# A two-layer graph kernel: preparation and first node pass reordered with evacuations on ScalarE, second node pass written out as a pipeline, lists in bf16

**Profiler page.** How to read it: one execution, slowest core, us unless ns; L and a number is a source line. 1 busy time by engine, 2 the same in 40 slices (tenths; PEclk the granted TensorE clock), 3 DMA queues, 4 the chain that set the end, 5 groups by cost and what they waited for, 6 DMA issues and landing times. The chain is left out here.

```text
span 2092.7 us, 51609 instructions
## 1 busy us (share of the span) xinstructions
PE 1712.9 (82%) x12757; PEld 1446.8 (69%) x12757; DVE 1548.4 (74%) x4361; ACT 1099.6 (53%) x2410; POOL 1422.5 (68%) x1449
## 2 busy tenths in 40 slices
PE   2868888888887888788788876737899899999888
PEld 1436766666666666667667654527898898989888
DVE  8637777777777777777777746635787887878787
ACT  0324434444444434344344412326898898888887
POOL 3437777777777777777777733446777777777775
PEclk7558889999999989999999976768999999999999
DMA  1344444444444454445444413656565666666563
GB/s 43 113 132 135 133 130 133 134 130 136 133 136 140 131 133 133 130 134 135 127 135 140 132 36 51 76 54 164 163 170 162 167 167 165 168 162 168 159 178 98
DMA packets 221742, 275.48 MB, mean 132 GB/s; under 512 B 73478, under 2 KB 173260, under 8 KB 221700
## 3 DMA queue, kind: packets, MB, share of 16 engines
q1 hardware_dynamic: 165157, 176.73, 31.2%
q0 software_dynamic: 43424, 90.09, 16.7%
q10 hardware_dynamic: 13120, 8.19, 1.2%
HBM read 256.56 MB, written 18.31 MB: 131 GB/s over the span
## 5 line engine op out<-in xcount | busy, mean ns | idle before, releaser
L596 POOL DMA_INDIRECT e_gathered<-p_table,e_idx x832 | 801.8, 964 | 288.8 <-issue 265.4
L1367 POOL DMA_INDIRECT all_hT<-w_table,e_idx x525 | 499.2, 951 | 179.8 <-issue 152.9
L1403 PE MATMUL ps<-all_hT,all_h 128*125 128x129 f32 x3300 | 415.3, 281 | 43.9 <-DVE all_h L1501 43.4
L1403 PEld LDWEIGHTS ps<-all_hT,all_h 128*125 128x125 f32 x3300 | 393.2, 193 | 60.0 <-DVE all_h L1501 55.7
L1501 DVE SCALAR_TENSOR_TENSOR all_h<-all_iota,late_at_node,ps 128x250 f32<-128x250 f32 x800 | 325.2, 471 | 105.6 <-ACT ps L1447 104.0
L697 ACT ACTIVATE e_silu<-e_z 128x512 f32<-128x512 f32 x208 | 130.9, 629 | 513.8 <-DVE e_z L723 513.8
L608 PE MATMUL ps<-e_one,e_silu 128*128 128x42 f32 x1664 | 231.9, 291 | 174.5 <-ACT e_silu L697 127.2
L608 PEld LDWEIGHTS ps<-e_one,e_silu 128*128 128x128 f32 x1664 | 209.0, 197 | 210.1 <-ACT e_silu L697 154.1
L654 PEld LDWEIGHTS ps<-all_w,e_attr 128*128 128x128 f32 x1664 | 309.9, 219 | 63.9 <-DMA e_attr<-in_attrT 15.7
L654 PE MATMUL ps<-all_w,e_attr 128*128 128x128 f32 x1664 | 333.0, 324 | 15.5 <-DMA e_window<-q_split 15.5
L1436 ACT ACTIVATE all_aggT<-e_s_src,all_hT 128x250 f32<-128x250 f32 x725 | 295.6, 490 | 50.6 <-DMA all_hT<-w_table,e_idx 44.6
(11 more groups left out here) (248 smaller groups left out, 2248.4 us busy)
## 6 DMA issues: line engine op xcount, KB each, us to landing
e_attr<-in_attrT SPq DMA_DIRECT2D x104, 512.0 KB
all_h<-w_table SPq DMA_DIRECT2D x150, 198.0 KB
e_window<-w_table SPq DMA_DIRECT2D x150, 198.0 KB
e_rel<-edge_rows SPq DMA_DIRECT2D x104, 252.0 KB
e_gathered<-p_table,e_idx POOLq DMA_INDIRECT x832
all_hT<-w_table,e_idx POOLq DMA_INDIRECT x525
e_window<-q_split SPq DMA_DIRECT2D x208, 31.5 KB
n_x<-in_x SPq DMA_DIRECT2D x20, 320.0 KB
```

The costliest lines, as they stand in the source:

```text
L596: pool.indirect_dma_start(b.gathered[u][:, j * H:(j + 1) * H], None, d.p_table[:, :], bass.IndirectOffsetOnAxis(ap=b.idx[u][:, j:j + 1], a ...
L1367: pool.indirect_dma_start(b.rows[a][:, t * WT:(t + 1) * WT], None, d.w_table[:, :], bass.IndirectOffsetOnAxis(ap=b.idx[a][:, t:t + 1], axi ...
L1403: ins = pe.matmul(sums_ps[u][:, h, :], b.hot[a % 2][:, t * BN + h * BH:t * BN + (h + 1) * BH], b.rows[a][:, t * WT:t * WT + AW], start=(a ...
```

**Starting point.**

| | before |
|---|---|
| median of 3 runs | 2096.76 us (2094.11 to 2101.68) |
| the profiled execution's own time | 2094.59 us |
| its span in the profile | 2092.7 us |
| mean granted TensorE clock | 0.883 |
| busy: PE / PEld / DVE / ACT / POOL | 82% / 69% / 74% / 53% / 68% |
| first ACT instruction of `node_pass_one` | 46.25 us |
| first ACT instruction of `edges_one` | 147.72 us |
| first PE instruction of `node_pass_two` | 1235.02 us |
| first ACT instruction of `edges_two` | 1407.98 us |

**Computes.**

```python
h = relu(layernorm(x))
# layer 0
m     = silu(concat([h[src], h[dst], edge_attr]) @ W1 + b1) @ W2 + b2
agg   = segment_sum(m, dst)
h_new = silu(concat([h, agg]) @ U1 + ub1) @ U2 + ub2
x     = x + layernorm(h + h_new) * gamma + beta
h = relu(layernorm(x))
# layer 1
Wh    = h @ W
score = Wh[src] @ a_src + Wh[dst] @ a_dst
e     = exp(-leaky_relu(score, 0.2))
x     = x + elu(segment_sum(e * Wh[dst], src) / segment_sum(e, src))
```

**Modification.** In `prepare` the copies from PSUM (evacuations) go from DVE to ACT, the casts and transposes of the source and destination indices are ordered so that each starts when its own load has landed, the zero fills of `aggT`, `degree` and `lists` become DMAs from a tile of zeros on ACT's queue, started once all of `x` has been loaded, and the ten loads of `x` are issued here, into the buffer `m.h`. `node_pass_one` is written out chunk by chunk without a loop, works in place in `m.h` and `m.hT` (POOL's copy of `hT` goes), and issues its stores on SP. The lists are held in bf16, so the two casts of POOL go and the split's matrix products are in bf16. The check of the slots moves from the end of `edges_one` into `node_pass_two`, where the judgement comes after the chunks. `node_pass_two` is written out as a pipeline over thirteen steps: in one step the engines work on up to four different chunks, ACT instead of DVE applies the first norm, buffers are two to four deep, and the column stored to `s_row` is turned into a row by PE and ACT before its store. In the new code `stats`, `mean`, `variance` and `shift` are the steps of a layer norm on DVE, as in `norm_measure` before; `root` is POOL's power.

The diff, cut to its core:

```diff
-def prepare(nc, d, m, ps):
+def prepare(nc, d, m, ps, sm):
...
+            for k in range(NC):
+                sp.dma_start(tiles(m.h[:, k * CW:(k + 1) * CW]), chunk_rows(d.x, k)).then_inc(sm.x_in[k], 16)
...
-            pool.memset(m.aggT[:, :], 0.0).then_inc(s.sums_zeroed, 1)
-            pool.memset(m.degree[:, :], 0.0).then_inc(s.sums_zeroed, 1)
-            pool.memset(m.lists[:, :], 0.0).then_inc(s.sums_zeroed, 1)
...
+            def turn(q, col):
+                for half in range(2):
+                    act.wait_ge(s.tr_ps, 2 * q + half + 1)
+                    act.activation(grouped(col, half), turned(q, half), ACT.Copy).then_inc(s.tr_evac, 1)
+            def keep(out, got, sem):
+                act.activation(out, got, ACT.Copy).then_inc(sem, 1)
+            turn(0, m.src_c)
+            turn(1, m.dst_c)
...
+            act.wait_ge(s.zeros_ready, 1)
+            act.wait_ge(sm.x_in[NC - 1], 16)
+            act.dma_start(tiles(m.aggT[:, :]), over_tiles(m.zeros[:, 0:H], [P, NT, H])).then_inc(sm.zeroed, 16)
+            act.dma_start(tiles(m.degree[:, :]), over_tiles(m.zeros[0:2, 0:H], [2, NT, H])).then_inc(sm.zeroed, 16)
+            act.dma_start(tiles(m.lists[:, :].bitcast(F32)), over_tiles(m.zeros[0:3 * NB, 0:H], [3 * NB, LC // 2 // H, H])).then_inc(sm.zeroed, 16)
+            act.wait_ge(s.first_used, 9)
...
-            for q, col in enumerate((m.src_c, m.dst_c, m.rel_c)):
-                dve.wait_ge(s.tr_ps, 2 * q + 2)
-                for half in range(2):
-                    got = ps[:, 2 * q + half, 0:HS * G].rearrange("p (j g) -> p j g", g=G)
-                    ins = dve.tensor_copy(col[:, :].rearrange("p (g j) -> p j g", j=SUB)[:, half * HS:(half + 1) * HS, :], got)
-                    ins.then_inc(s.tr_evac, 1)
-            dve.wait_ge(s.tr_evac, 6)
...
-def node_pass_one(nc, d, m, ps):
+def node_pass_one(nc, d, m, ps, sm):
...
+            for k in range(NC):
+                u = k % 2
+                wait(sp, s.p_moved, k + 1)
+                sp.dma_start(chunk_rows(d.p_table, k), tiles(b.p[u][:, :])).then_inc(s.p_out[u], 16)
+                wait(sp, s.low, k + 1)
+                sp.dma_start(chunk_rows(d.q_split, k), tiles(b.qs[u][:, :], 3 * H)).then_inc(s.qs_out[u], 16)
...
+            for k in range(-3, NC):
+                if k + 3 < NC:
+                    stats(k + 3)
+                if 0 <= k + 2 < NC:
+                    apply(k + 2)
+                if k + 3 < NC:
+                    mean(k + 3)
+                    variance(k + 3)
+                if k > 0:
+                    low(k - 1)
+                if k >= 0:
+                    rest(k)
+            low(NC - 1)
+            dve.wait_ge(sm.zeroed, 48)
...
+            for k in range(-2, NC):
+                if 0 <= k + 1 < NC:
+                    move(k + 1)
+                if k > 0:
+                    mid(k - 1)
+                if k + 2 < NC:
+                    positive(k + 2)
+                if k >= 0:
+                    p_and_high(k)
+            mid(NC - 1)
...
+            for k in range(-2, NC):
+                if k >= 0:
+                    products(k)
+                if k + 2 < NC:
+                    transposes(k + 2)
...
-        step = Chain(dve, s.inside)
-        step.did(dve.tensor_reduce(b.most[:, :], m.slots[:, :], X, ALU.max))
-        step.did(dve.tensor_reduce(b.least[:, :], m.slots[:, :], X, ALU.min))
...
-                sp.dma_start(chunk_rows(d.s_row, k), tiles(b.ws[u][:, :], WT)[:, :, SS:SS + 1], allow_slow_non_contiguous=True).then_inc(s.ws_out[u], 16)
...
+            def store_rows(k):
+                wait(sp, s.row_moved, k + 1)
+                sp.dma_start(rows(d.s_row, k * CW, CW).rearrange("(t p) o -> t (p o)", p=P), b.row[k % 2][:, :]).then_inc(s.row_out[k % 2], 16)
                 wait(sp, s.scaled, k + 1)
+                sp.dma_start(chunk_rows(d.w_table[1:], k), tiles(b.ws[k % 3][:, :], WT)).then_inc(s.ws_out[k % 3], 16)
...
+            def turn_row(k):
+                wait(pe, s.wh_moved, 2 * (k + 1))
+                pe.transpose(row_ps, tiles(b.ws[k % 3][:, :], WT)[:, :, SS], m.ident[:, :]).then_inc(s.row_ps, 1)
...
-                pe.wait_ge(s.judged, 1)
-            hidden(0, 0, 0)
-            hidden(0, 0, 1)
-            split()
-            judge()
-            turn_pairs(pe, turn)
...
+            for k in range(-2, NC + 3):
+                if there(k - 3):
+                    project(k - 3)
+                if there(k + 2):
+                    hidden(k + 2)
+                if k == -2:
+                    split()
+                if there(k - 2):
+                    transposes(k - 2)
+                if there(k + 1):
+                    update(k + 1)
+                if there(k - 3):
+                    turn_row(k - 3)
+                if k == NC:
+                    judge()
+            agree()
...
+            def apply(k):
+                wait(act, sa.shifted, k + 1)
+                for t in range(CT):
+                    y = b.y[k % 2][:, t * H:(t + 1) * H]
+                    act.activation(y, y, ACT.Identity, bias=b.shift_a[k % 2][:, t:t + 1], scale=na.inv[k % 2][:, t:t + 1]).then_inc(s.normed, 1)
...
+            for k in range(-2, NC + 3):
+                if there(k - 1):
+                    apply(k - 1)
+                if there(k - 3):
+                    move_rows(k - 3)
+                if there(k - 2):
+                    norm(k - 2)
+                if there(k + 2):
+                    hidden(k + 2)
+                if there(k - 2):
+                    move(k - 2)
+                if there(k - 3):
+                    move_row(k - 3)
...
-            pool.tensor_copy(l.lists[:, :], m.lists[:, :]).then_inc(s.copied, 1)
-            pool.tensor_copy(l.join[:, :], m.join[:, :]).then_inc(s.copied, 1)
...
+            for k in range(0, NC + 3):
+                if there(k - 2):
+                    root(sb, nb, k - 2, s.relued, CT * (k - 3))
+                if there(k + 1):
+                    bias(k + 1)
+                if there(k):
+                    root(sa, na, k, s.normed, CT * (k - 1))
+                if there(k - 3):
+                    scale(k - 3)
...
+            for k in range(0, NC + 2):
+                if there(k):
+                    new_rows(k)
+                    wait(dve, s.y_ready, k + 1)
+                    stats(sa, na, k, b.y[k % 2][:, :])
+                if there(k - 2):
+                    shift(sb, nb, k - 2, b.shift_b, s.relued, CT * (k - 3))
+                if there(k):
+                    mean(sa, na, k)
+                    variance(sa, na, k)
+                if there(k - 1):
+                    gamma(k - 1)
+                    residual(k - 1)
+                if there(k):
+                    shift(sa, na, k, b.shift_a, s.normed, CT * (k - 1))
+                if there(k - 1):
+                    wait(dve, s.x1_ready, k)
+                    stats(sb, nb, k - 1, b.x1[(k - 1) % 3][:, :])
+                    mean(sb, nb, k - 1)
+                    variance(sb, nb, k - 1)
+                if k == 0:
+                    firsts()
+                    slots_inside()
             judge()
...
...
-        m = buffers(nc, ctx, "all", h=([P, ROWS], F32), hT=([P, ROWS], F32), aggT=([P, ROWS], F32), degree=([2, ROWS], F32), lists=([3 * NB, LC], F32),
+        m = buffers(nc, ctx, "all", h=([P, ROWS], F32), hT=([P, ROWS], F32), aggT=([P, ROWS], F32), degree=([2, ROWS], F32), lists=([3 * NB, LC], BF16),
```

More of the change, by code:

```diff
@@ L223, in _ @@
             own.then(dve.tensor_copy(m.iota_p[:, :], b.iota_p_i[:, :]))
[L224 to L236, removed]
+            dve.tensor_scalar(m.ident[:, :], m.iota_n[:, :], m.iota_p[:, :], None, ALU.is_equal).then_inc(s.ident, 1)
             own.did(dve.tensor_scalar(m.iota_250[:, :], b.iota_n_i[:, 0:BN], 1.0, None, ALU.add))
@@ L279, in _ @@
             own.did(dve.scalar_tensor_tensor(vals[:, :, 2], m.dst_c[:, :], 1.0, b.part_c[:, :], ALU.add, ALU.subtract))
[L281 to L302, removed]
+            dve.wait_ge(s.b1_moved, 1)
             own.then(dve.tensor_copy(b.b1_high[:, :], b.b1[:, :]))
@@ L407, in node_pass_one, with x_of, hT_of @@
         block = ctx.enter_context(nc.Block())
+        def x_of(k):
+            return m.h[:, k * CW:(k + 1) * CW]
+        def hT_of(k):
+            return m.hT[:, k * CW:(k + 1) * CW]
         @block.sync
         def _(sp):
-            def load(k, u):
-                wait(sp, s.normed, CT * (k - 1))
-                sp.dma_start(tiles(b.x[u][:, :]), chunk_rows(d.x, k)).then_inc(s.x_in[u], 16)
-            def turn(i):
-                if not (isinstance(i, int) and i == NC // 2 - 1):
-                    for u in range(2):
-                        load(2 * i + u + 2, u)
-            load(0, 0)
-            load(1, 1)
-            turn_pairs(sp, turn)
+            for k in range(NC):
[4 more added lines that the diff above has]
```

(174 more changed lines are left out.)

485 lines of the change are left out of this document (226 added, 259 removed).

**Outcome.** Faster: a run takes 4.4% less time than it did.

| | before | after |
|---|---|---|
| median | 2099.22 us (4 runs, 2094.11 to 2104.51) | 2007.37 us (4 runs, 2002.06 to 2013.93) |
| ratio after / before | | 0.9564 (95%: 0.9524 to 0.9604) |
| the profiled execution's own time | 2094.59 us | 2005.29 us |
| its span in the profile | 2092.7 us | 2003.5 us |
| mean granted TensorE clock | 0.883 | 0.917 |

The account below looks back on a forecast made before the run. The prediction took PE to bound the first node pass and the engine-to-engine chain to add to PE's time in the second. Its terms, 10 + 14 + 27 + 8 + 5 = 64 us, gave 2096.8 to 2033 us, range 2004 to 2062.

Parts of the forecast that it names:

- Preparation: Before the first node pass: fills leave POOL, copies leave DVE, the load of all of x becomes the bound; 10 us saved.
- First node pass: From 46.25 to 147.72 us: written out, PE hardly waits and its clock should rise; 7 us a chunk, 14 us saved.
- Second node pass, pace: First to tenth update: the pipeline breaks the engine-to-engine chain, DVE hands ACT one norm; 9.5 us a chunk, 27 us saved.
- Judgement and split before the first update: Start of the second node pass: the judgement no longer stands before the first update, the split gets cheaper; 8 us saved.
- End of the second node pass: Between the last update and the next stage, 34.4 us: the scattered store of single elements goes; 5 us saved.
- Edge stages: The two edge stages, outside which the change acts: they should stay as they are, 0 us.
- The way to a slower kernel: Both node passes: PE stays at its lower clock, DMA fills hold back stores and first pass's end; about 2105 us, chance 0.05.

**Why the direction was right and the sum too small.**

The main cause of the 92 us is order, in two places. In the second node pass the engines now work on different chunks at the same time, and a chunk takes 7.6 us instead of 12.5 us; with only VectorE and GpSimd put back into the old order, chunk after chunk, the kernel took 2044.4 us instead of 2007.4 us and 12.6 us a chunk. In the first node pass TensorE no longer stops between two sets of transposes, so that it stays at its faster level, 2.4 GHz, once it has reached it; with TensorE alone put back into pairs of chunks the kernel took 2029.7 us. In both places the order acts twice, by the waits that it removes and by TensorE's clock, which rises when they are gone.

That the time fell into the range is in part luck. The four gains that came about were all forecast too small, by 37 us together in the two traces; the end of the second node pass and the edge stages took 12 us of that back.

- **Preparation, 10 us forecast, 12.0 measured.** The size was nearly right, by luck, for the bound was only half right. The prediction said that the load of all of x would bound the stage, and had no term for issuing the fills as DMAs. The load did hold back the fills, which ACT starts only when all of x has landed, at 20.4 us; but what then holds the stage to 34.25 us is ACT issuing them (10.83 us for one), while DVE was done at 26.0 us. With the fills back on POOL the next stage began at 38.7 us, 7.5 us sooner than in the kernel before and 4.5 us later than in the changed one.
- **First node pass, 14 us forecast, 27.6 measured.** The mechanism was right, a clock that rises when PE hardly waits; the term was mis-sized: 7 us a chunk were forecast, 5.3 us measured, against 8.0 us before. The 7 us lie between what a chunk costs PE at the slower level, 8.0 us, and at the faster, 4.5 us. PE's row of two products went from 1.22 us to 0.70 us after the second chunk and stayed there. With the transposes in pairs again PE waited 2.04 us, the row went back to 1.22 us, and the pace to 8.1 us; 20.3 of the 25.5 us that came back were PE's busy time. How much is gained also depends on when the faster level comes: with the same order of this stage it took 71.3 to 79.1 us in four traces, 73.9 us in the one counted here.
- **Second node pass, pace, 27 us forecast, 43.8 measured.** Again the mechanism was right and the size short: 9.5 us a chunk forecast, 7.64 measured. The forecast set the pace close to PE's cost of 10.1 us a chunk at a granted clock of 0.74; the clock rose to 0.95 here, and PE was busy 25.39 of 30 us at the new pace, 6.5 us a chunk. Overlap alone could not have reached 7.6 us, with PE at 10.1. One part of the step was wrong: that handing the first norm from DVE to ACT would help. With the norm back on DVE, in the new order, the kernel took 2004.8 us, no difference. DVE was then busy 29.14 of 30 us and set a pace of 8.2 us in the steady part; without the norm the pace is 7.6 us, held by PE as its waits read, which are only 0.5 us a chunk, and over all ten chunks the two come to 7.84 and 7.74 us.
- **Judgement and split before the first update, 8 us forecast, 12.9 measured.** The kernel before with bf16 lists alone was 7.9 us faster and had its first update 7.9 us sooner; the remaining 5.0 us fit the moved judgement, less the second chunk's products, which now come before the first update; that part was not run by itself.
- **End of the second node pass, 5 us saved forecast, 2.6 us lost.** The scattered store did go: from the last store's issue to the next stage it is 5.4 us instead of 11.75 us. But the pipeline must be drained: from the last addition to the last store it is 29.3 us instead of 21.2 us, since each engine takes the last chunk only at its turn in three more steps: PE projects the last three chunks at 1287.9, 1296.0 and 1303.8 us, about 8 us apart. The prediction had no term for it. The lines are these, of the kernel before and then after:

```profile
1375.03 0.82 DVE L1220 TENSOR_TENSOR n_y<-ps,all_h 128x640 f32<-128x640 f32 x1 [1.29 <-PE ps L1084]
...
1396.23 0.53 SPq L1047 DMA_DIRECT2D s_row<-n_ws  x1
```

```profile
1280.50 0.82 DVE L1236 TENSOR_TENSOR n_y<-ps,all_h 128x640 f32<-128x640 f32 x1 [1.18 <-PE ps L1059]
...
1309.77 0.37 SPq L1025 DMA_DIRECT2D w_table<-n_ws  x1
```

- **Edge stages, no change forecast, 4.5 us lost in the two traces.** The first of them became 0.9 us longer although the check of the slots, 3.0 us at its end, has left it. The second took 684.7 us in the trace of the kernel before and 688.1 to 689.8 us in all six traces with bf16 lists, so its 3.6 us may belong to them. Both are within the scatter of the runs (2002 to 2014 us for the changed kernel), and the cause stays open.
- **The way to a slower kernel** was that PE would stay at the slower level and the DMA fills would hold back the stores. Neither happened: the rows of 0.70 us and the granted clock of 0.95 show the first, and the first node pass ended 8.7 us after its last copy of `p`, not later than before (9.2 us).

The Trainium skill, "TensorE: Matmul & The Clock Gate", section "A second HAM failure mode: psum-queue depth-cycling", describes, for a kernel in bf16, TensorE idling so often for short times between groups of matmuls that its clock swings between the two levels. This case, in fp32, agrees in kind: where PE stood still for about 2 us between its sets of transposes, the same two products went from 1.22 to 0.70 us and back to 1.22, once in a trace, and once those waits were gone they took 0.70 us from 61.8 us to the last product.

**What to carry to other kernels.**

When a stage runs in chunks and its engines wait for one another within a chunk, count each engine's busy time per chunk: the largest of them bounds what a pipelined order can reach. Here DVE's 8.0 us and PE's 10.1 us were counted of 12.5 us, and 7.6 us was reached, because DVE gave up one norm and PE's part fell to 6.5 us. Which engine applied that norm mattered far less than the order. Count TensorE's part at both of its levels, for taking away its waits may also give the faster one. Charge the drain: every step of depth puts another turn of each engine between the last chunk and the next stage.

**What the runs showed of the hardware.**

- A fill on POOL can hold up DVE's operations beside it for its whole length: the identity's comparison, 0.29 us alone, took 5.39 us and ended 0.09 us after the fill. Not every operation waits: DVE's memset of 128x1664 elements took 1.45 us both beside a fill on POOL and without one. The Trainium skill, "SBUF — State Buffer", section "Who interferes with whom", calls the pair of ports that the two engines share an exclusive lock, where the later one blocks until the first is done. The trace agrees for the comparison, to 0.09 us.
- Issuing a DMA can take long behind a large one on the same queue: a fill of 50 KB took 10.83 us to issue on ACT's queue behind one of 3200 KB, and the next one, of 675 KB, took 0.96 us. Why the second waited is not shown; from 20.4 to 32.0 us the DMA engines moved 2.67 MB, so by estimate most of the large one's 3.28 MB had gone when the issue ended.
- TensorE fell back to the slower level after waits of 2.0 to 2.3 us between two sets of transposes, in each of the three traces that have them (2.26 us in the kernel before, 2.04 us with the pairs put back and with the bf16 lists alone), and kept the faster one over waits of 0.4 to 0.9 us. A wait of that length did not keep it from rising: with the pairs put back it rose 3.7 us after one of 2.04 us.
